# Six of twenty adjacency tiles multiplied in plain fp32 instead of as rounded and remainder parts

**Profiler page.** The page is one execution under the profiler, slowest core; times in us unless marked ns, Lnnn a source line. Parts: engine busy times, 40 slices in busy tenths (PEclk is TensorE's granted clock), DMA queues, the critical chain, the costliest instruction groups (busy, mean ns, idle before and its releaser), DMA issues.

```text
span 64.6 us, 989 instructions; the slowest of 8 cores (63.3 to 64.6 us)
## 1 busy us (share of the span) xinstructions
PE 57.3 (89%) x321; PEld 46.2 (71%) x321; DVE 43.2 (67%) x122; ACT 41.9 (65%) x106; POOL 3.5 (5%) x10
## 2 busy tenths in 40 slices
PE   5949579989999999999999999999999999999500
PEld 1303345845788888885588699999999999989400
DVE  0000846946999969605599999999885839837830
ACT  5300355555999655505799999999588954587640
POOL 1001211000000000070000000000000000000030
PEclk9999999999999999999999999999999999999999
DMA  0598999799999999999999999889810000000022
GB/s 0 143 312 158 306 344 293 211 280 299 348 380 361 339 303 306 276 262 340 391 346 298 326 288 271 254 273 221 207 54 0 0 0 0 0 0 0 0 81 81
DMA packets 6676, 13.49 MB, mean 209 GB/s; under 512 B 752, under 2 KB 2416, under 8 KB 6672
## 3 DMA queue, kind: packets, MB, share of 16 engines
q1 hardware_dynamic: 6624, 13.31, 67.9%
q0 software_dynamic: 48, 0.13, 0.6%
HBM read 13.18 MB, written 0.26 MB: 208 GB/s over the span
## 4 chain that ended last, share of the span: by engine, by line
PE 42%; DMA 38%; ACT 5%; DVE 5%; SPq 4%; issue 1%; ACTq 0%
DMA raw<-in_full 38%; PE ps_ax L435 20%; PE ps_half L435 14%; SPq L167 4%; DVE lo L313 2%; PE ps_z L474 2%; ACT hi L205 2%; PE ps_m L486 1%; ACT hi L203 1%; PE ps_z L495 1%; PE ps_z L464 1%; PE ps_z L466 1%; ACT y_out L231 1%; PE ps_z L465 1%; ACT std L225 1%
## 5 line engine op out<-in xcount | busy, mean ns | idle before, releaser
L205 ACT ACTIVATE hi<-raw 128x256 fp32r<-128x256 f32 (+1 forms) x43 | 20.9, 500 | 5.1 <-DMA raw<-in_full 4.4
L313 DVE TENSOR_TENSOR lo<-raw,hi 128x256 fp32r<-128x256 f32 (+1 forms) x43 | 22.6, 538 | 1.1
L435 PE MATMUL ps_ax<-hi 128*128 128x512 f32 (+1 forms) x62 | 19.5, 364 | 1.8 <-ACT hi L205 1.5
L203 ACT ACTIVATE hi<-raw 128x256 fp32r<-128x256 f32 x30 | 12.4, 414 | 9.9 <-DMA raw<-in_full 9.6
L435 PE MATMUL ps_ax<-hi,lo 128*128 128x512 f32 (+1 forms) x62 | 18.6, 349 | 0.0
L435 PE MATMUL ps_ax<-lo,hi 128*128 128x512 f32 (+1 forms) x62 | 18.5, 349 | 0.0
L308 DVE TENSOR_TENSOR lo<-raw,hi 128x256 fp32r<-128x256 f32 x31 | 13.0, 420 | 6.7 <-ACT hi L203 6.5
L435 PEld LDWEIGHTS ps_ax<-hi 128*128 128x128 f32 x62 | 11.2, 189 | 6.1 <-ACT hi L205 3.7
L435 PEld LDWEIGHTS ps_ax<-hi,lo 128*128 128x128 f32 x62 | 11.7, 189 | 1.6
L435 PEld LDWEIGHTS ps_ax<-lo,hi 128*128 128x128 f32 x62 | 11.7, 189 | 1.6
L435 PE MATMUL ps_half<-hi 128*128 128x256 f32 x24 | 6.9, 287 | 0.0
(11 more groups left out here) (60 smaller groups left out, 44.8 us busy)
## 6 DMA issues: line engine op xcount, KB each, us to landing
raw<-in_full SPq DMA_DIRECT2D x20, 384.0 KB, 11.3
raw<-in_first SPq DMA_DIRECT2D x12, 256.0 KB, 8.7
raw<-in_second SPq DMA_DIRECT2D x12, 128.0 KB, 3.6
par<-in_params SPq DMA_DIRECT2D x1, 580.0 KB, 12.3
out<-y_out POOLq DMA_DIRECT2D x1, 128.0 KB, 2.1
out<-y_out SPq DMA_DIRECT2D x1, 128.0 KB, 1.7
```

The source lines that it names most:

```text
L203: nc.scalar.activation(hi[:, s, X0:A0], raw[:, r, X0:A0], ACT.Copy).then_inc(x_hi_ready, 1)
L205: nc.scalar.activation(hi[:, s, cols], raw[:, r, cols], ACT.Copy).then_inc(hi_ready, 1)
L313: nc.vector.tensor_tensor(lo[:, s, cols], raw[:, r, cols], hi[:, s, cols].bitcast(F32), ALU.subtract).then_inc(lo_ready, 1)
L435: return nc.tensor.matmul(dst, x_part[:, s, x], adj_part[:, s, cols], start=start, stop=stop, skip_group_check=reopened)
```

**Timings so far.**

| | before |
|---|---|
| time, median of 3 runs | 66.44 us (66.07 to 66.67) |
| the profiled execution's own time | 66.39 us |
| span of its slowest core (core 4; the others 63.3 and up) | 64.6 us |
| TensorE matmul busy | 57.3 us (89%) |
| VectorE busy | 43.2 us (67%) |
| ScalarE busy | 41.9 us (65%) |
| matmuls on split parts, L435, 512 columns | 0.39 to 0.41 us each, 38 of each of three kinds |
| loads of whole tiles, issue to landing | 11.3 us median |
| share of the chain that ended last: loads of whole tiles | 38% |
| the same: split matmuls of tiles and of first halves | 20% and 14% |

**Reference program.**

```python
def branch(x, a, eps, W, b):              # adj is 4096 x 4096, x is 4096 x 128
    ax = a @ x
    h = ax + (1.0 + eps[0]) * ax
    for i in range(3):
        h = relu(h @ W[i].T + b[i])
    return h

out1 = branch(x,  adj, eps1, W1, b1)
out2 = branch(x2, adj, eps2, W2, b2)
return layernorm(x + concatenate((out1, out2), axis=1) @ Wm.T + bm)
```

**Modification.** Tiles 1 to 5 join tile 0: TensorE multiplies them in plain fp32 from `raw`, two matmuls a tile. Splitting begins with tile 6. The loads into the slots of tiles 0 to 5 wait for TensorE's use of the tile, and the counts of the other waits are shifted.

```diff
@@
+    FIRST_SPLIT = 6
...
+        def splits(i):
+
+            return i - FIRST_SPLIT + 1
...
-                if i == RAW:
-
-                    sp.wait_ge(tile_used, 1)
-                elif i > RAW:
-
-                    sp.wait_ge(lo_ready, i - RAW)
+                if RAW <= i < RAW + FIRST_SPLIT:
+
+                    sp.wait_ge(tile_used, i - RAW + 1)
+                elif i >= RAW + FIRST_SPLIT:
+
+                    sp.wait_ge(lo_ready, splits(i - RAW))
...
-                if 1 < i < TILES:
+                if FIRST_SPLIT < i < TILES:
                     nc.scalar.activation(hi[:, s, X0:A0], raw[:, r, X0:A0], ACT.Copy).then_inc(x_hi_ready, 1)
...
-            for i in range(1, W_SPLIT_AT):
+            for i in range(FIRST_SPLIT, W_SPLIT_AT):
                 split_hi(i)
...
-                if i == 1:
-
-                    dve.wait_ge(raw_landed[r], 16)
+                if i == FIRST_SPLIT:
+
+                    dve.wait_ge(raw_landed[r], (i // RAW + 1) * 16)
                     nc.vector.tensor_copy(hi[:, s, X0:A0], raw[:, r, X0:A0]).then_inc(first_x_hi_ready, 1)
                     dve.wait_ge(first_x_hi_ready, 1)
...
-            for i in range(1, W_SPLIT_AT):
+            for i in range(FIRST_SPLIT, W_SPLIT_AT):
                 split_lo(i)
...
-            pe.wait_ge(raw_landed[0], 16)
-            for b in range(2):
-                last = nc.tensor.matmul(ps_ax[b][:], raw[:, 0, X0 + b * D:X0 + (b + 1) * D], raw[:, 0, A0:],
-                                        start=True, stop=False)
-            last.then_inc(tile_used, 1)
+            for t in range(FIRST_SPLIT):
+                pe.wait_ge(raw_landed[t], 16)
+                for b in range(2):
+                    last = nc.tensor.matmul(ps_ax[b][:], raw[:, t, X0 + b * D:X0 + (b + 1) * D], raw[:, t, A0:],
+                                            start=t == 0, stop=False)
+                last.then_inc(tile_used, 1)
 
             pe.wait_ge(first_x_hi_ready, 1)
-            for t in range(1, FULL):
+            for t in range(FIRST_SPLIT, FULL):
...
```

More of the change, by code:

```diff
@@ L304, in split_lo @@
                 if i < TILES:
-                    if i > 1:
-                        dve.wait_ge(x_hi_ready, i - 1)
+                    if i > FIRST_SPLIT:
+                        dve.wait_ge(x_hi_ready, i - FIRST_SPLIT)
                     nc.vector.tensor_tensor(lo[:, s, X0:A0], raw[:, r, X0:A0], hi[:, s, X0:A0].bitcast(F32),
                                             ALU.subtract).then_inc(x_lo_ready, 1)
-                dve.wait_ge(hi_ready, i)
+                dve.wait_ge(hi_ready, splits(i))
                 cols = adj_cols(i)
@@ L444, in first_half @@
             def first_half(b, k):
-                pe.wait_ge(lo_ready, FULL + k)
+                pe.wait_ge(lo_ready, splits(FULL + k))
                 dst, cols = ps_half[b][:, 0:HW], slice(A0, H2)
@@ L452, in second_half @@
             def second_half(b, k):
-                pe.wait_ge(lo_ready, TILES + k)
+                pe.wait_ge(lo_ready, splits(TILES + k))
                 dst, cols = ps_ax[b][:, HW:], slice(H2, BLOCK)
@@ L500, in _ @@
                 nc.tensor.matmul(ps_z[0][:], warm[:, 0:P], warm, start=True, stop=True)
-            pe.wait_ge(raw_landed[0], 16)
-            for b in range(2):
-                last = nc.tensor.matmul(ps_ax[b][:], raw[:, 0, X0 + b * D:X0 + (b + 1) * D], raw[:, 0, A0:],
-                                        start=True, stop=False)
-            last.then_inc(tile_used, 1)
+            for t in range(FIRST_SPLIT):
[4 more added lines that the diff above has]
+                last.then_inc(tile_used, 1)
             pe.wait_ge(first_x_hi_ready, 1)
-            for t in range(1, FULL):
+            for t in range(FIRST_SPLIT, FULL):
                 for x_part, adj_part, ready in ((hi, hi, hi_ready), (lo, hi, x_lo_ready), (hi, lo, lo_ready)):
-                    pe.wait_ge(ready, t)
+                    pe.wait_ge(ready, splits(t))
                     for b in range(2):
```

**Forecast.** TensorE and the loads were taken to share the limit; dearer plain products against rounding no longer waited for, with landings nearly unmoved, put tile 17 0 to 0.2 us earlier, giving 66.3 us, range 65.7 to 66.9.

**Effect.** The kernel needs nearly the same time, 0.5% more.

The kernel became slower by half a per cent. Over 20 executions each, the median is 66.63 us (66.35 to 67.08) after the change and 66.44 us (65.81 to 67.53) before it; the ratio is 1.005, with a 95% interval of 1.0026 to 1.0073. Ratios here are formed from undisturbed executions only, medians from all, so the two can differ a little.

What follows compares the result with a forecast made beforehand.

Steps and rivals of the forecast that it cites:

- the rounding that is no longer waited for: Tiles 1 to 5: the wait for rounding, 0.6 to 1 us behind each landing, goes, against 0.36 us more TensorE work per tile.
- the sum: TensorE from tile 0 to tile 17: dearer products against rounding not waited for; tile 17 starts 0 to 0.2 us earlier.
- The plain tile at 4 x 0.43 = 1.72 us: TensorE, plain fp32 tile in steady running: four records estimated at 1.72 us, against about 1.36 us for a rounded tile.
- the gain: TensorE at tile 6: begins near 15.95 us instead of 16.31, 0.35 us earlier, then met by landings of tiles 16 and 17.
- a landing near 30 us gates TensorE: Late load: lands at 31.05 us, is rounded, and TensorE starts tile 17 at 32.06; the end moves only with that start.
- six plain tiles end at 15.1 us "if nothing waits": TensorE, first six tiles: from 4.75 us they end at 15.1; with tile 5's landing and a little backlog, near 15.4.
- tile 6 starts 0.35 us earlier: TensorE after the plain tiles: tile 6 lands at 15.32, needs 0.6 us of rounding, begins near 15.95 instead of 16.31.
- The rival: Tiles landing under 1.72 us apart: TensorE and loads fall behind, tile 17 about 0.8 us later, 67.2 us; over 1% slower: 0.12.
- The releases: Landing buffers: 1 to 5 released 0 to 0.6 us later, buffer 6 some 0.2 us earlier.
- the landings stay put: Loads in a full queue, taking 11 to 13 us: the landing at 31.05 us should stay within 0.2 us.

**Why the prediction was wrong.**

**Outcome.** The forecast was a little faster (66.3 us, most likely within 1%). Measured: 66.63 us against 66.44, ratio 1.005 (1.0026 to 1.0073). The size lay inside the range, the direction was wrong.

**The main cause.** Plain fp32 products of tiles 1 to 5 cost TensorE 0.36 us more each, 1.8 us together, and TensorE had less idle time to give than that. That it is the products and not the later release of the landing buffers is shown: with the releases delayed alone, the kernel took 0.9982 of the time before (0.9942 to 1.0022), and with 16 landing and 16 split buffers in both kernels, where none of the delayed loads waits for a buffer, the change still cost 1.008.

How much it costs depends on when TensorE's clock rises. On a core whose matmuls reach full pace early, the extra is about balanced by the rounding that is no longer waited for: the seven such cores of the changed kernel started tile 7 at 17.18 us on average, the eight cores of the kernel before at 17.18, and with plain products cut to 400 of the 512 columns, as cheap as rounded ones, it was 16.69. A core that runs at half pace (records 0.85 us apart, not 0.43) until 8 to 10 us has no such waits left: it started tile 7 at 18.5 us and never waited for a load again. The time is that of the slowest of eight cores, so one such core can be enough.

What shows it: with 4 warming matmuls and not 7, half pace lasts until 6.9 to 10.1 us on all cores of both kernels; there the changed kernel took 1.0084 (1.0046 to 1.0121) of the kernel before and the unchanged products 0.9972 (0.9928 to 1.0017). On a core of each whose chain holds no wait for a load, the 20 whole tiles took TensorE 32.30 and 30.46 us, 1.84 us apart. Between 6 and 36 us TensorE waited for loads or roundings of whole tiles for 1.5 us a core on average before the change and 0.7 after it; with 4 warming matmuls 0.4 in the unchanged kernel and never in the changed one. With 8 warming matmuls, half pace ended by 6.8 us on all eight cores of the trace and the changed kernel took 1.0005 (0.9949 to 1.006), in line with it but too wide to show that the cost was gone.

**What held of the sum.** The plain tile at 4 x 0.43 = 1.72 us was measured nearly so: on a core at full pace tile 1 started at 6.85 us and tile 7 at 16.93, which leaves (16.93 - 6.85 - 1.36) / 5 = 1.74 us a plain tile. On core 4, whose rows the sum used, even the gain came: tile 6 was forecast near 15.95 us and started at 15.87, and tile 7 started 0.47 us earlier than before. The line before the change and the one after it, both of core 4:

```profile
17.81 0.62 PE L435 MATMUL ps_ax<-hi 128*128 128x512 f32 x2
...
17.34 0.62 PE L440 MATMUL ps_ax<-hi 128*128 128x512 f32 x2
```

There the products of the first halves then started at 36.37 us instead of 36.44. That a landing near 30 us gates TensorE held on the slowest core.

**The step that failed: six plain tiles end at 15.1 us "if nothing waits", and so tile 6 starts 0.35 us earlier.** It took the clock and the landings of one core for all eight. Core 4 had tile 0's four records in 1.99 us; on core 1 the same four took 3.78 us, which stood in the same trace. With half pace until 8.9 us the sum reads 4.49 + 6 x 1.72 + 1.36 + (8.9 - 4.5) / 2 = 18.4 us for tile 7, measured 18.47. The same sum with rounded products, 4.52 + 1.72 + 6 x 1.36 + (8.3 - 4.5) / 2 = 16.3 us, is close to the 16.67 measured on core 1 of the kernel before, where TensorE had caught up with its loads by tile 3: that tile was there at 10.10 us, when its rounding began, and its product started at 11.10. Averaged over the eight cores tile 7 started at 17.34 us after the change and 17.18 before: 0.16 us later, not 0.35 earlier.

**The rival named TensorE rightly, but missed its main trigger.** It had TensorE falling behind where tiles land fast, and the later releases delaying the loads. The one core that fell far behind did so through its clock. Fast landings alone did little: core 7, at full pace from 3.4 us, multiplied tiles 1 to 5 without a gap and behind its loads, and still started tile 7 at 16.93 us, against 16.98 before. The delay of the loads didn't come.

**The releases were mis-sized, and it didn't matter.** Buffers 1 to 5 were said to be free 0 to 0.6 us later and buffer 6 a little earlier. In fact tiles 11 to 15 were issued 0.8 to 1.3 us later and tile 16 1.0 us later, because the queue issues in order behind them. That the landings stay put was right: tile 16 landed at 28.96 us on average against 28.80, tile 17 at 30.04 against 30.17.

**What stays open.** How the 0.5% divides between executions with a late core and the others. In the profiled execution of the changed kernel the slowest core, at 64.8 us, was one with an early clock whose tile 16 landed late, and the late core ended at 64.5 us. That a late core is behind the missing fast executions (none of 20 came under 66.35 us, where the kernel before had 65.81) is not shown. The interval with 8 warming matmuls is also wide enough to leave up to 0.4 us of cost without a late clock. The kernel before was not run with 8; that 4 cost it nothing makes it unlikely that 8 would help it through the clock.

**What to carry to other kernels.**

When work is moved onto the engine that paces the kernel, its room is not the idle time on the core shown but on the worst of all cores: look at every core's start, and at the same instruction's length on each, before using one core's numbers. A plain fp32 product saved work on two other engines and cost TensorE 1.72 us a tile instead of 1.36; that is worth it only where TensorE waits on every core, also with a late clock. And a later release need not cost anything: here loads were issued 1.0 to 1.5 us later into a queue that took over 10 us from issue to landing, and landed no later.

**What the runs showed that I had not expected.**

- The stage ahead of the first tile moves the time at which full pace begins. With 7 warming matmuls TensorE sat idle up to 0.8 us before tile 0, and half pace ended anywhere from 3.4 to 9.8 us; with 4 (idle 1.1 to 1.9 us) from 6.9 to 10.1; with 8, in one trace, from 3.6 to 6.8. The granted-clock column read 1.00 all the same.
- In the kernel before, half pace until 6.9 to 10.1 us on all cores cost nothing measurable (0.9972, 0.9928 to 1.0017): even the core with 10.1 us caught up with its loads, and waited 1.08 us for a tile before 30.71 us.
- After a run of plain products without a gap, the start of the next product in the records is misleading. On core 7 after the change, in the timeline:

```profile
6.85 8.85 PE L511 MATMUL ps_ax<-raw 128*128 128x512 f32 x20 [0.46 <-DMA raw<-in_full]
15.14 1.03 PE L440 MATMUL ps_ax<-hi 128*128 128x512 f32 x2
16.00 0.63 PE L440 MATMUL ps_ax<-hi,lo 128*128 128x512 f32 x2
...
16.93 0.62 PE L440 MATMUL ps_ax<-hi 128*128 128x512 f32 x2
```

  The first rounded pair seems to take 0.86 us where others take 0.46. But tile 6 also starts 0.3 us sooner than five plain tiles allow (6.85 + 5 x 1.72 = 15.45), and from tile 1 to tile 7 the sum holds: 6.85 + 5 x 1.72 + 1.36 = 16.81 against 16.93. So going from one kind to the other cost 0.1 us at most, and tile 7, not tile 6, is the one to compare.
